# Front stage of a two-layer decoder on eight cores: clamps on VectorE, the causal mask as a stage of its own, odd lanes' row groups turned by two, new orders

## The diff under test

The clamps gdvM and gateM go from GpSimd to VectorE. The self-attention's mask product (bf16, all 128 rows) is written ahead of the scores, in stages M0 and M2 of TensorE alone, and the scores are added to it. Odd lanes take units 2, 3 in their first pair and 0, 1 in their second. GpSimd's key-mask operation becomes a stage of its own. All four orders are new; of each, only a part is shown.

```diff
 ORDER = {
...
     "pe": (
-        "0011000101102102310131000210130102210331213013021210230101301210123323202032031231312002131013212303"
-        "2102303203102201233123212302332002130312310321023101310002101301022103312130130212102301013012101233"
...
+        "0011000010110211023001130110012011302201313201323100131222020310231301122013233020321031231003212130"
+        "1320123023023302301212021332132212033200320310231130321102300113011001201130220131320132310013122202"
...
+        def unit_at(s, at):
+
+            return (at + 2 * (s % 2)) % NU
...
+            if stage in (t + "S0", t + "S2", t + "M0", t + "M2"):
+                pair = (0, 1) if stage[-1] == "0" else (2, 3)
+                if stage[1] == "M" or t == "x":
+                    for at in pair:
+                        if at >= 2:
+
+                            pe.wait_ge(ph.act[s], ph.AC.upto(it, f"{t}PT{at - 2}"))
+                        else:
+
+                            pe.wait_ge(ph.act[s], ph.AC.upto(it, t + "v"))
+                        if t == "s":
+                            mm(n.bank[at % 2][:, :], ident_bf[:, :], causal_qk[:, :].unsqueeze(1).broadcast_to([P, HU, P]), start=True, stop=False)
             if stage in (t + "S0", t + "S2"):
-                pair = (0, 1) if stage == t + "S0" else (2, 3)
                 if pair[0] == 0:
 
-                    pe.wait_ge(ph.act[s], ph.AC.upto(it, t + "v"))
                     pe.wait_ge(ph.dve[s], ph.DV.upto(it, t + "Kbd"))
-                for u in pair:
-                    if u >= 2:
-
-                        pe.wait_ge(ph.act[s], ph.AC.upto(it, f"{t}PT{u - 2}"))
-                    rows = slice(QR * u, QR * (u + 1))
-                    mm(n.bank[u % 2][:, :], n.qT[rows, :], n.Kbd[rows, :, :], start=True, stop=False)
-                if t == "x" and pair[0] == 0:
-
-                    pe.wait_ge(ph.pool[s], ph.PO.upto(it, "mask"))
-                for u in pair:
-                    out, rows = n.bank[u % 2], slice(QR * u, QR * (u + 1))
+                    if t == "x":
+
+                        pe.wait_ge(ph.pool[s], ph.PO.upto(it, "mask"))
+                for at in pair:
+                    rows = slice(QR * unit_at(s, at), QR * (unit_at(s, at) + 1))
+                    last = mm(n.bank[at % 2][:, :], n.qT[rows, :], n.Kbd[rows, :, :], start=(t == "x"), stop=(t == "s"))
                     if t == "s":
-                        last = mm(out[:, :], ident_bf[:, :], causal_qk[:, :].unsqueeze(1).broadcast_to([P, HU, P]), start=False, stop=True)
-                    else:
-                        last = mm(out[:, :], ones_bf[rows, :], n.maskrow[rows, :].unsqueeze(1).broadcast_to([QR, HU, P]), start=False, stop=True)
-                    last.then_inc(ph.pe[s], ph.PE.step(s, f"{t}S{u}"))
...
+                if t == "x":
+                    for at in pair:
+                        rows = slice(QR * unit_at(s, at), QR * (unit_at(s, at) + 1))
+                        mm(n.bank[at % 2][:, :], ones_bf[rows, :], n.maskrow[rows, :].unsqueeze(1).broadcast_to([QR, HU, P]), start=False, stop=True)\
+                            .then_inc(ph.pe[s], ph.PE.step(s, f"{t}S{at}"))
...
-                    elif stage == "gdvM":
-
-                        pool.wait_ge(act_did[s], AC.upto(it, "vE"))
-                        then(pool.tensor_scalar(n.e[:, 0:3 * P], n.e[:, 0:3 * P], HIGH, None, ALU.min), "gdvM")
...
-                    elif stage == "gateM":
-
-                        pool.wait_ge(act_did[s], AC.upto(it, "gateE"))
-                        then(pool.tensor_scalar(n.e[:, :], n.e[:, :], HIGH, None, ALU.min), "gateM")
+                    elif stage == "mask":
+
...
+                    if stage == "gdvM":
+                        dve.wait_ge(act_did[s], AC.upto(it, "vE"))
+                        then(dve.tensor_scalar(n.e[:, 0:3 * P], n.e[:, 0:3 * P], HIGH, None, ALU.min), "gdvM")
+                    elif stage == "gateM":
+                        dve.wait_ge(act_did[s], AC.upto(it, "gateE"))
+                        then(dve.tensor_scalar(n.e[:, :], n.e[:, :], HIGH, None, ALU.min), "gateM")
```

More of the change, by code:

```diff
@@ L120 @@
     "pool": (
[L121 to L124, removed]
+        "0011000111223322332300110123232300011010011122233322332300110123232300011010011122233322332300110123"
+        "2323000110100111222333223323001101232323000110100111222333223323001101232323000110100111222333223323"
@@ L125 @@
+        "0011012323230001101001112223332233230011012323230001101001112223332233230011012323230123"
     ),
     "pe": (
-        "0011000101102102310131000210130102210331213013021210230101301210123323202032031231312002131013212303"
-        "2102303203102201233123212302332002130312310321023101310002101301022103312130130212102301013012101233"
-        "2320203203123131200213101321230321023032031022012331232123023320021303123103210231013100021013010221"
-        "0331213013021210230101301210123323202032031231312002131013212303210230320310220123312321230233200213"
@@ L131 @@
[L131 to L135, removed]
@@ L136 @@
-        "0310220123312321230233200213031231032102310131000210130102210331213013021210230101301210123323202032"
-        "03123131200213101321230321023032031222331232232332233233"
+        "0011000010110211023001130110012011302201313201323100131222020310231301122013233020321031231003212130"
+        "1320123023023302301212021332132212033200320310231130321102300113011001201130220131320132310013122202"
+        "0310231301122013233020321031231003212130132012302302330230121202133213221203320032031023113032110230"
@@ new lines @@
+        "0113011001201130220131320132310013122202031023130112201323302032103123100321213013201230230233023012"
+        "1202133213221203320032031023113032110230011301100120113022013132013231001312220203102313011220132330"
+        "2032103123100321213013201230230233023012120213321322120332003203102311303211023001130110012011302201"
+        "3132013231001312220203102313011220132330203210312310032121301320123023023302301212021332132212033200"
+        "3203102311303211023001130110012011302201313201323100131222020310231301122013233020321031231003212130"
@@ L138 @@
+        "1320123023023302301212021332132212033200320310231130321102300113011001201130220131320132310013122202"
+        "0310231301122013233020321031231003212130132012302302330230121202133213221203320032031023113032110230"
+        "0113011001201130220131320132310013122202031023130112201323302032103123100321213013201230230233023121"
+        "22332132223323232333"
     ),
     "act": (
-        "0010110001110202311230300211031223103010212103301100211233230203112320021313120233022133000212103312"
@@ L141 @@
[L141 to L145, removed]
@@ L146 @@
-        "0203112320021313120233022133000212103312021231032300123213102302311230300211031223103010212103301100"
-        "2112332302031123200213131202330221330002121033120212310323001232131023023112303002110312231030102121"
-        "0330110021123323020311232002131312023302213300212133222332323233"
+        "0010101001112002321130300121103221330100122100313210120213332001312003212310312230320230310221013302"
+        "1221013302031232311320023211303001211032213301001221003132101202133320013120032123103122303202303102"
@@ new lines @@
+        "2101330212210133020312323113200232113030012110322133010012210031321012021333200131200321231031223032"
+        "0230310221013302122101330203123231132002321130300121103221330100122100313210120213332001312003212310"
+        "3122303202303102210133021221013302031232311320023211303001211032213301001221003132101202133320013120"
+        "0321231031223032023031022101330212210133020312323113200232113030012110322133010012210031321012021333"
+        "2001312003212310312230320230310221013302122101330203123231132002321130300121103221330100122100313210"
@@ L149 @@
+        "1202133320013120032123103122303202303102210133021221013302031232311320023211303001211032213301001221"
+        "0031321012021333200131200321231031223032023310221332122332323233"
     ),
     "dve": (
-        "0100101100211300213213200311202011330021231300112233120233022133220301321023031021310021130021321320"
-        "0311202011330021231300112233120233022133220301321023031021310021130021321320031120201133002123130011"
-        "2233120233022133220301321023031021310021130021321320031120201133002123130011223312023302213322030132"
@@ L154 @@
[L154 to L157, removed]
+        "0010101011200321130210313202001311200211330021123030112322330220313220313202033112012303120113200321"
+        "1302103132020013112002113300211230301123223302203132203132020331120123031201132003211302103132020013"
@@ new lines @@
+        "1120021133002112303011232233022031322031320203311201230312011320032113021031320200131120021133002112"
+        "3030112322330220313220313202033112012303120113200321130210313202001311200211330021123030112322330220"
+        "3132203132020331120123031201132003211302103132020013112002113300211230301123223302203132203132020331"
```

(48 more changed lines are left out.)

## The computation

```python
# self part: recurrence, causal attention (16 heads of 8, 128 tokens), gated FFN
x = x + min_gru(rmsnorm(x, w_rms_mix), Wg, bg, Wv, bv, Wd, bd)   # sigmoid(g)*tanh(v), a = .001+.998*sigmoid(d), scan
x = x + sliding_attn(rmsnorm(x, w_rms_attn), Wqkv, Wo)
x = x + linear(silu(linear(rmsnorm(x, w_rms_ffn), Wgate)) * linear(., Wup), Wout)
x = _layernorm(x_in + x)
# cross part: 16 heads, keys masked per sequence
x = _layernorm(x + softmax(where(context_mask, q @ k.T * scale, -max)) @ v @ Wo)
...
# then: quantised FFN, second layer
```

## Where the time went without the edit

| | before |
|---|---|
| median of 3 runs (lowest to highest) | 1059.03 us (1057.08 to 1063.16) |
| profiled execution's own time | 1061.24 us |
| its slowest core's span | 1059.5 us |
| busy: TensorE, VectorE, ScalarE, GpSimd | 944.4, 665.6, 596.9, 291.7 us |
| score products (512 columns), busy | 147.0 us |
| row minimum and subtraction on VectorE, each | 0.68 and 0.69 us |

### One profiled run, no edit

The page is one execution under the profiler, slowest core; times in us unless marked ns, Lnnn a source line. Parts: engine busy times, 40 slices in busy tenths (PEclk is TensorE's granted clock), DMA queues, the critical chain, the costliest instruction groups (busy, mean ns, idle before and its releaser), DMA issues. The chain is left out here.

```text
span 1059.5 us, 24965 instructions; the slowest of 8 cores (1048.3 to 1059.5 us)
## 1 busy us (share of the span) xinstructions
PE 944.4 (89%) x10514; PEld 662.7 (63%) x10514; DVE 665.6 (63%) x1289; ACT 596.9 (56%) x1461; POOL 291.7 (28%) x518
## 2 busy tenths in 40 slices
PE   4999899989999998989998999899669899999987
PEld 3667567567666766766675776676326666566663
DVE  1676877768667775766767577686655444455433
ACT  3556755765775575576567557655725634446332
POOL 4323532352352244234235323521000110020100
PEclk9999999999999999999999999999769999799998
DMA  5500000000000000000000000000000000000000
GB/s 129 158 11 9 2 3 11 9 4 11 9 1 6 13 4 4 12 9 3 11 9 2 3 12 9 2 1 2 6 0 2 4 5 5 4 5 2 2 3 6
DMA packets 21584, 13.30 MB, mean 13 GB/s; under 512 B 9440, under 2 KB 19744, under 8 KB 21472
## 3 DMA queue, kind: packets, MB, share of 16 engines
q1 hardware_dynamic: 21472, 11.70, 4.5%
HBM read 11.43 MB, written 0.26 MB: 11 GB/s over the span
## 5 line engine op out<-in xcount | busy, mean ns | idle before, releaser
L442 DVE TENSOR_REDUCE m_front<-banks 128x4 f32<-128x512 f32 x256 | 174.6, 682 | 47.5 <-PE banks L377 29.9
L444 DVE TENSOR_TENSOR zels_front<-banks,m_front 128x512 f32<-128x512 f32 x256 | 177.0, 691 | 8.8
L422 ACT ACTIVATE PT_front<-banks 128x512 f32<-128x512 f32 x256 | 148.4, 594 | 59.4 <-PE banks L387 58.4
L387 PE MATMUL banks<-ident,zels_front 128*128 128x128 f32 x1024 | 152.1, 279 | 4.2 <-DVE zels_front L444 3.7
L370 PE MATMUL banks<-Kbd_front,qT_front 32*128 32x512 f32 x512 | 147.0, 640 | 0.6 <-ACT PT_front L422 0.4
L387 PEld LDWEIGHTS banks<-ident,zels_front 128*128 128x128 f32 x1024 | 118.2, 142 | 33.6 <-DVE zels_front L444 14.9
L1187 POOL TENSOR_TENSOR PT<-zels,unit 128x512 f32<-128x512 f32 x20 | 25.5, 1277 | 231.9 <-ACT zels L1561 195.5
L607 ACT ACTIVATE rstd_front<-banks,eps 128x128 f32<-128x128 f32 x160 | 58.7, 367 | 46.9 <-PE banks L777 30.2
L395 PE MATMUL banks<-PT_front,V_front 128*32 128x128 f32 x2048 | 69.8, 276 | 14.2 <-ACT PT_front L422 14.1
L395 PEld LDWEIGHTS banks<-PT_front,V_front 128*32 128x32 f32 x2048 | 51.4, 109 | 28.0 <-ACT PT_front L422 22.8
L333 PE MATMUL banks<-w_q,ident_bf 128*128 128x512 bf16 x202 | 62.6, 411 | 4.6 <-issue 2.3
(11 more groups left out here) (315 smaller groups left out, 1929.3 us busy)
## 6 DMA issues: line engine op xcount, KB each, us to landing
x_front<-in_xT_dram SPq DMA_DIRECT2D x32, 64.0 KB, 2.6
ctxT_front<-in_ctxT_dram SPq DMA_DIRECT2D x32, 48.0 KB, 1.9
mask_u_front<-in_key_mask_dram SPq DMA_DIRECT2D x32, 16.0 KB, 3.2
x_all<-in_w_r_dram SPq DMA_DIRECT2D x2, 256.0 KB, 6.3
w_q<-in_w_q_dram SPq DMA_DIRECT2D x1, 512.0 KB, 4.5
w_k<-in_w_k_dram SPq DMA_DIRECT2D x1, 512.0 KB, 5.6
w_v<-in_w_v_dram SPq DMA_DIRECT2D x1, 512.0 KB, 5.8
w_o_t<-in_w_o_t_dram SPq DMA_DIRECT2D x1, 512.0 KB, 6.7
```

Of the source, the lines that this page charges most:

```text
L387: last = xp(out[:, j * P:(j + 1) * P], n.zels[:, u, j * P:(j + 1) * P], ident[:, :])
L422: act.activation(n.PT[:, u, :], n.bank[u % 2][:, :], ACT.Exp, scale=-1.0).then_inc(ph.act[s], ph.AC.step(s, f"{t}PT{u}"))
L442: dve.tensor_reduce(top, scores, AX_X, ALU.min).then_inc(ph.dve[s], ph.DV.step(s, f"{t}max{u}"))
L444: dve.tensor_tensor(n.zels[:, u, :].rearrange("p (h k) -> p h k", h=HU), scores, top.unsqueeze(2).broadcast_to([P, HU, P]), ALU.subtract). ...
```

## Forecast, written ahead of the run

The prediction took TensorE to bound the first 760 us, the stretch the change acts on. From 1059 us it took 24 us for overlapping score products and 6 us of idle time, giving 1029 us, range 1008 to 1058.

## Measured

New time over old: 0.9508, so faster.

The time fell from 1058.43 us to 1008.71 us (medians); the ratio is 0.9508, with a 95% interval of 0.947 to 0.9546. That is 50 us, where 30 were forecast, and at the very edge of the range: 0.9508 of the 1059 us that the forecast started from is 1007 us, against a lower bound of 1008.

What follows compares the result with a forecast made beforehand.

Steps and rivals of the forecast that it cites:

- TensorE bounds the front: First 760 us: TensorE busy 91 to 92 us of each 100, against 68 to 71 for VectorE and 64 for ScalarE.
- Four score products of two lanes run together when they use different row groups: Score stages on TensorE: with odd lanes on the other row groups, each meeting saves about one pair, taken as 1.0 us.
- 24 meetings of two lanes' score pairs: First score stages directly behind each other three times a round, in self- and cross-attention: 24 us less TensorE work.
- The clamps cost VectorE at most 27 us: Clamps moved from GpSimd, 85 us there, add at most 27 us to VectorE, which its 68 to 71% busy affords.
- The shorter links, and the mask off the path from scores to VectorE: Two links per block's chain shorten by about 0.8 and 1.1 us; with the mask moved, perhaps 6 us of TensorE idle returns.
- The way to the other side: Products do not overlap across lanes; score bursts and clamps queue on VectorE, idling TensorE: about 1068 us; slower given 0.14.
- The two wrong terms: The 24 us saved where two lanes' score products meet, and the 6 us of TensorE idle time returned.

## Afterwards

### Why the time fell further than forecast, and by another way

**The main cause.** The change gains 50 us, of which 47 lie in the front (the first layer's attention blocks, four lanes of them in work at a time) on the profiled cores: TensorE's idle time there falls from 75.6 to 40.2 us, and its work from 671.7 to 659.6 us. The idle time went because the clamps left GpSimd and because the orders were fitted to the shorter clamps; 9 us of it went because the causal mask is written ahead of the scores. With everything of the change but the clamps back on GpSimd the kernel took 1051.2 us, 43 us more than the 1008.2 of the whole change. With the new orders alone it took 1077.8 us, 19 us more than before; with the clamps alone moved, in the old orders, 1041.4 us. So the orders are worth some 18 us with the clamps on VectorE (1041.4 to about 1023) and lose 19 us with them on GpSimd. The 43 and the 19 us hold for the places that the clamps were given in GpSimd's order; better places were not looked for.

A way from before to after, one part at a time, in us: 1058.4; clamps on VectorE, 1041.4; new orders as well, about 1023 (1021.0 and 1024.6); the causal mask written ahead of the scores as well, 1018.6; the turn (odd lanes take the other two row groups first) as well, 1008.2. The steps are 17, 18, 4 and 10, in this order of taking them; in the old orders the mask and the turn brought nothing (1044.9 against 1041.4). TensorE's idle time in the front along the same way (medians of the eight profiled cores) is 75.6, 61.2, 48.4, 39.5 and 40.3 us. So of the 35 us that went, 14 go with the clamps, 13 with the orders and 9 with the early mask; the turn takes no idle time away, its gain is work.

**How a clamp reaches TensorE, which the clamps do not touch.** ScalarE works in its order. When the sigmoid's logarithm waits for a clamp, the exponentials behind it, of another lane, wait too, and those free the score banks for TensorE. With the clamps on GpSimd, in the new orders, ScalarE waited 50.8 us for them in 550 us, on VectorE 19.4 us; and TensorE waited 18.5 us for those exponentials at two places where it waited 4.1 us with the clamps on VectorE. The Trainium skill, "PSUM — Partial Sum Buffer", section "Engine vs sequencer instructions", says the same of the queues of ScalarE, VectorE and GpSimd: they are strictly first in, first out; the traces here agree, with a 1.70 us wait for a clamp in front of exponentials of another lane. The second way is GpSimd's own order. With the clamps on VectorE and work of their sizes left on GpSimd, waited for by nobody, the kernel took 1025.7 us: 17 of the 43 us come back by GpSimd's load alone, which leaves 26 for the shorter wait on the path. Half of the 17 is idle time (49.1 us against 40.3, medians of eight cores), as TensorE waits for inputs that GpSimd makes later; the other half is longer busy time of the same products (666.4 us against 658.1), with a granted clock of 0.98 to 0.99 from 100 to 650 us instead of 1.00. The substitute operations ran somewhat longer than the clamps, so that 17 is rather too much than too little.

**Step by step.**

- TensorE bounds the front: right. It was 91 to 92% busy and is 97% busy now.
- Four score products of two lanes run together when they use different row groups: right where nothing stands between them. In self-attention of lanes 2 and 3 four take 1.14 us.
- 24 meetings of two lanes' score pairs, 1 us saved at each, 24 us: wrong, and the first step that failed. In cross-attention each lane's key-mask products come right behind its score pair, and products start in program order. The second lane's pair starts only once the first lane's masks have started, 1.00 us after the first pair, and the turn saves 0.08 us of 2.35. Only the eight self-attention meetings count (1.14 us for four products, 1.99 without the turn): without the turn the front ends 8.5 us later, all of it work.
- The clamps cost VectorE at most 27 us, which it affords: right. They are 26 us there (13.5 and 12.7), and VectorE is at 77 to 80%.
- The shorter links, and the mask off the path from scores to VectorE, return perhaps 6 us of TensorE's idle time: the step that failed most. No row gave the 6; the idle time of the front, which the forecast put at some 65 us, was 75.6, and 35 of it went. The forecast took a clamp as two links of its own block's chain. The clamp held up the orders of two engines, ScalarE's and GpSimd's, and so other blocks.
- The mask alone took 9 us of idle time away, more than the 6 forecast for mask and links together; as 3.5 us of busy time came with it, it is worth some 5 us.
- The forecast left the new orders out, except for the meetings. With the clamps on VectorE they are worth some 18 us.
- The way to the other side, in which the products do not overlap and VectorE, with the clamps on it, leaves TensorE more idle: its first half came in cross-attention only; its second did not come, as TensorE's idle time fell.

The two wrong terms pull in opposite ways (16 us too many, 29 too few), so that the sum was off by no more than 20 us: that is luck. They make 13 of the 20; 4 more are work in the front that no run traces to one part (12 us went, 8 of them by the turn), and 3 lie outside the front of the profiled cores.

### What to carry to other kernels

In a kernel of fixed, interleaved orders, a slow step costs what stands behind it in the queue of the engine that waits for it. Look for who waits for the step, and what that engine would do next for the other lanes. Move the step first and then fit the orders: new orders without the faster step lost 19 us here. Two lanes' products on different row groups ran together here only where nothing on the first lane's row groups stood between them: 1.14 us for four with nothing between, 2.27 us with the masks, the first lane's between the two pairs. And a waiting TensorE can cost more than the wait: with GpSimd loaded again, 9 us more idle time went with 8 us more busy time and a lower granted clock.

### What the runs showed that was not expected

- A clamp with one tensor as input was 2.9 times (384 columns, 1.17 us against 0.40) to 3.5 times (512 columns, 1.49 against 0.42) as long on GpSimd as on VectorE. The Trainium skill, "GPSIMD Engine Reference", section "4.1 Engine selection", advises VectorE for elementwise work, which agrees, but calls operations of one input roughly line-rate on GpSimd, which differs from this measurement; the measurement decides.
- The substitute work on GpSimd ran longer than the clamps themselves had there: 1.29 against 1.17 us, and 1.68 against 1.49 us (mean). It started after the same wait as VectorE's clamps did, and VectorE's clamp of 384 columns took 0.44 us beside it against 0.40 without. Whether the two engines were in each other's way was not tried.

```profile
L699 POOL TENSOR_SCALAR idle_work<-idle_work 128x512 f32<-128x512 f32 x32 | 53.8, 1680 | 10.8 <-ACT zels_front L830 10.5
L695 POOL TENSOR_SCALAR idle_work<-idle_work 128x384 f32<-128x384 f32 x32 | 41.4, 1293 | 31.7 <-ACT zels_front L823 31.7
```
